# Fourteen written-out loops of a transformer block become loops of the hardware, on one core

## The chip, the core and the metric

The kernel runs on one core of a Trainium2 chip (trn2). The metric is the device time of one execution in microseconds. The program is one launch; everything between its inputs and its output in HBM counts.

## The reference

```python
x = hidden_states                        # (4, 1024, 256): 4096 tokens of width 256
x = x + 0.5 * ffn(layernorm(x))          # 8 experts of inner width 176, 2 per token
x = x + attention(layernorm(x))          # causal, 16 heads of 16, with rotary angles
x = x + 0.5 * ffn(layernorm(x))

# ffn: every token goes to its two likeliest experts
probs = softmax(x @ gate_w.T);  top_w, sel = top_k(probs, 2);  top_w /= sum(top_w)
h = silu(x @ w_gate[e]) * (x @ w_up[e]);  out = sum over its two e of top_w * (h @ w_down[e])
```

Both FFNs use the same weights. All arithmetic is float32 in the reference.

## The kernel before

The 4096 tokens are 32 tiles of 128 (NT = 32). The program is a row of phases with a barrier behind each: setup, first FFN, projection, attention, output, second FFN. In each phase every engine (SP, POOL, DVE, ACT, PE) has a function of its own; they meet only at semaphores, which count up: `eng.wait_ge(sem, n)` holds an engine until the count is n. PE is the matmul engine, DVE and ACT are the vector and the activation engine, POOL is GpSimd, and SP only starts transfers.

An FFN (`ffn_phase`) goes through these stages:

- *Routing.* ACT normalises a tile (`normalise`) and stores it to `xn_dram`, PE turns it and multiplies by the gate, DVE finds the two best experts (`take_max`, `take_index`, `keep_index`). Beside it POOL splits the experts' weights into a high and a low part.
- *Slots.* The 8192 pairs of token and expert are sorted by expert into 71 slot tiles of 128 (SLOT_TILES = 71) with one-hot matrices from DVE and matmuls on PE (L500 to L521, L711 to L719). The result is `token_i` and `pair_i`, 128 x 71 integers: column j holds, for slot tile j, which row of `xn_dram` to fetch and to which row of `y_dram` to write.
- *Expert steps.* For slot tile j POOL gathers 128 rows with an indirect DMA (`gather`, L358), PE turns them (`turn_x`), ACT and DVE split them (`x_high`, `x_low`), PE multiplies by the gate and up weights of the tile's expert (`gate_up`, L738), ACT and DVE make h (`silu`, `h_product`), PE turns h and multiplies by the down weights (`turn_h`, `down`), ACT copies y out of PSUM (`y_copy`, L632), and POOL scatters it with another indirect DMA (`scatter`, L364). POOL's function `step(j, ...)` issues the gather of tile j + 5 and then the scatter of tile j - 2, and all of POOL's order is this list of steps. The expert of a tile is a number that PE loads into a register, so PE has register instructions between its matmuls already.
- *Mixing.* SP loads y back, DVE adds it to x with the tokens' weights (L553).

The attention (`attention_phase`) takes 16 groups, a batch entry and four heads each. In a group PE computes scores twice: a first pass of 48 units, from which DVE takes the row maxima (L1272, L1274), and a second pass of 24 units (L1371), from which ACT takes exponentials (L1339); POOL cuts the triangles (L1253), and PE multiplies by V (L1384). The first pass of the next group is woven into the second pass of this one by a table (`passed_in`).

In the kernel before, all these are Python loops: each engine's program has every tile's instructions written out one behind the other, with constants for every wait, address and index. Two waits that fall on one instruction are split: one stays on it, the other goes to an instruction ahead of it. A wait that is marked with `alone` is always on an instruction of its own.

Of the kernel before, what the change touches and what calls it, by code (L numbers as in the profile page):

```python
# [19 lines left out]
I32 = mybir.dt.int32  # L20
# [134 lines left out]
def ffn_phase(nc, tag, cst, x_sb, rstd, nmr, gate_sb, w_gate, w_up, w_down, xn_dram, y_dram, spare, out):  # L155
# [3 lines left out]
    with Semaphores(nc) as sems, ctx:  # L159
# [74 lines left out]
        pair_i = sb("pair_i", [P, SLOT_TILES], I32)  # L234
        token_i = sb("token_i", [P, SLOT_TILES], I32)

        xg_at = carved[0]
# [40 lines left out]
        owner_summed, owner_copied, owner_ready = sem("owner_summed"), sem("owner_copied"), sem("owner_ready")  # L278
        slots_ready, pool_init = sem("slots_ready"), sem("pool_init")
        gathered = [sem(f"gathered{i}") for i in range(4)]  # L280
        scattered = [sem(f"scattered{i}") for i in range(4)]
# [13 lines left out]
        def expert_steps(eng, step):  # L295


            for j in range(SLOT_TILES + 2):
                step(j, j % 4)
# [8 lines left out]
        def _(sp):  # L308
# [8 lines left out]
            for q in range(4):  # L317
                sp.wait_ge(scattered[q], 16 * len(range(q, SLOT_TILES, 4)))
            for i in range(0, NT // 8):
                for u in range(8):  # L320
                    t = 8 * i + u
                    sp.wait_ge(mixed, t - 7 + 8)
                    sp.dma_start(yb[:, u, :, :].rearrange("p c d -> p (c d)"),
                                 y_dram[bass.ds(t * P * TOPK, P * TOPK), :].rearrange("(p c) d -> p (c d)", c=TOPK)
                                 ).then_inc(y_in[u], 16)
# [8 lines left out]
        def _(pool):  # L334
# [42 lines left out]

            for j in range(-5, SLOT_TILES + 2):
                fixed_step(j)

        @block.vector
        def _(dve):
# [39 lines left out]
            for t in range(8):  # L422
# [6 lines left out]
                if t >= 2:  # L429
                    keep_index(t - 2, t - 2)  # L430
            for i in range(1, NT // 8 - 1):
                for u in range(8):
                    if u % 4 == 0:
                        turn_copies(2 * i + u // 4 + 2, u // 4)
                        logits_copy(2 * i + u // 4 + 1, 1 - u // 4)
                    take_max(i, u)
                    take_index(8 * i + u - 1, (u - 1) % 8)
                    keep_index(8 * i + u - 2, (u - 2) % 8)
# [66 lines left out]
            tiles = cst("count")[:, 0:SLOT_TILES].unsqueeze(1).to_broadcast([P, 4, SLOT_TILES])  # L505
            for i in range(0, TOPK * NT // 16):
                for u in range(4):
# [62 lines left out]
            for u in range(8):  # L570
                mix_step(0, u)
            for i in range(1, NT // 8):
                for u in range(8):
                    mix_step(i, u)
# [9 lines left out]
        def _(act):  # L584
# [28 lines left out]
            for i in range(2):  # L613
                for u in range(8):
                    route(i, u)
            for i in range(2, NT // 8):
                for u in range(8):
                    route(i, u)
# [41 lines left out]
        def _(pe):  # L660
# [34 lines left out]
            for i in range(2):  # L695
                for u in range(8):
                    route(i, u)
            for i in range(2, NT // 8):
                for u in range(8):
                    route(i, u)  # L700
# [9 lines left out]
            pe.sem_inc(one_hot_used, 2)  # L710
            for i in range(0, TOPK * NT // 16):  # L711
                for u in range(4):
# [72 lines left out]

            for i in range(SLOT_TILES // 8):
                eight(i)
# [120 lines left out]
def projection_phase(nc, cst, x_sb, rstd, nmr, v_sb, qkv_hi, qkv_lo, qk_dram, stacks):  # L908
# [3 lines left out]
    with Semaphores(nc) as sems, ctx:  # L912
# [34 lines left out]
        def tiles(eng, step):  # L947


            for t in range(8):  # L950
                step(t, t)
            for i in range(1, NT // 8 - 1):
                for u in range(8):
# [185 lines left out]
def attention_phase(nc, cst, v_sb, stacks):  # L1139
# [6 lines left out]
    with Semaphores(nc) as sems, ctx:  # L1146
# [32 lines left out]
        def groups(eng, group):  # L1179

            group(0, 0)
            for i in range(0, NGR // RING - 1):
                for r in range(RING):
# [264 lines left out]
def output_phase(nc, cst, x_sb, variance, mean, v_sb, wo_hi, wo_lo, out):  # L1448

    ctx = ExitStack()  # L1450
    with Semaphores(nc) as sems, ctx:
# [22 lines left out]
        def tiles(eng, step):  # L1474

            for t in range(8):
                step(t, t % 4)
            for i in range(2, NT // 4 - 1):
                for u in range(4):
# [68 lines left out]
        def _(dve):  # L1548
# [23 lines left out]
            for u in range(8):  # L1572
                step(0, u)
            for i in range(1, NT // 8):
                for u in range(8):
# [141 lines left out]
```

## Time and profile before

| what | us |
|---|---|
| median of 3 runs | 1383.82 |
| lowest and highest | 1373.72, 1384.89 |
| the profiled execution | 1384.89 |
| its span, from the first to the last instruction | 1383.1 |

The profile is of one execution. Its page has the busy time of each engine and the busy share in 40 slices; further views give the busy time in chosen stretches, the instructions in order of time with the idle time ahead of each, and groups of instructions by source line with what ended the idle time ahead of them. "Issue" stands for time in which an engine waited for nothing that the trace shows. PEld is the loading of a matmul's fixed operand, which runs beside PE.

### The profile page before, as it was taken

The numbers are of one execution on the slowest core, as the hardware profiler recorded it, in microseconds if no ns is written. First come the engines' busy times: TensorE is split into PE (matmuls) and PEld (weight loads), VectorE is DVE, ScalarE is ACT, GpSimd is POOL, SyncE is SP. The second block draws the span as 40 slices with busy tenths as digits, with TensorE's granted clock in tenths as the row PEclk, the third lists the DMA queues.
The fourth block names the chain that finished last, engine by engine and source line by source line (L and its number), as shares of the span: only waits on it lengthen the run. The fifth ranks groups of instructions, "written<-read, shape, count | busy, mean of one in ns | idle before, by whom it ended". The sixth has DMA issues, their size and how long they took to land. (4 is left out here: it accounts for less than half of the span.)

```text
span 1383.1 us, 24794 instructions
## 1 busy us (share of the span) xinstructions
PE 1062.0 (77%) x6860; PEld 659.1 (48%) x6860; DVE 902.7 (65%) x2963; ACT 638.1 (46%) x1314; POOL 569.7 (41%) x719
## 2 busy tenths in 40 slices
PE   2847999880593617999999999999987747888860
PEld 1226888870493512333333333333365237888850
DVE  5895344338682529888888888888456994433436
ACT  1502455440382420666666666666765303544530
POOL 1913777770482530222222222222203805777750
PEclk9968999995696865999999999999998878999995
DMA  6701333317044440111111111110003502223329
GB/s 218 218 1 42 97 98 100 98 59 233 11 109 129 132 136 14 49 56 60 57 52 53 58 58 58 56 50 2 2 1 93 156 1 63 91 92 96 97 94 325
DMA packets 86002, 118.06 MB, mean 85 GB/s; under 512 B 13278, under 2 KB 66284, under 8 KB 82672
## 3 DMA queue, kind: packets, MB, share of 16 engines
q1 hardware_dynamic: 59904, 71.36, 16.6%
q0 software_dynamic: 13632, 33.59, 7.8%
q10 hardware_dynamic: 12336, 11.54, 2.5%
q8 instruction: 62, 1.02, 0.3%
q14 instruction: 68, 0.56, 0.1%
HBM read 75.74 MB, written 43.78 MB: 86 GB/s over the span
## 5 line engine op out<-in xcount | busy, mean ns | idle before, releaser
L1339 ACT ACTIVATE a_probs<-a_ps_s 128x1024 f32<-128x1024 f32 (+3 forms) x384 | 294.3, 813 | 186.7 <-PE a_ps_s L1371 183.3
L1253 POOL TENSOR_SCALAR_AFFINE_SELECT a_probs<-a_probs 128x256 f32<-128x256 f32 x256 | 102.5, 406 | 383.4 <-ACT a_probs L1339 380.6
L1272 DVE CUSTOM_DVE_ANT_0 a_unused<-a_ps_m,const_sb 128x128 bf16<-128x128 f32 (+3 forms) x512 | 234.8, 486 | 37.5 <-PE a_ps_m L1356 31.4
L1356 PE MATMUL a_ps_m<-st_k,st_q 98*128 98x512 bf16 (+3 forms) x768 | 225.4, 345 | 38.1 <-PEq L152 26.6
L358 POOL DMA_INDIRECT v_sb<-xn_dram,f_token_i x142 | 145.6, 1026 | 139.1 <-issue 78.0
L1274 DVE TENSOR_REDUCE a_max_a<-a_ps_m 128x1 f32<-128x512 f32 x256 | 175.7, 686 | 14.7 <-PE a_ps_m L1356 13.4
L1371 PE MATMUL a_ps_s<-st_q,st_k 98*128 98x512 bf16 (+3 forms) x768 | 180.0, 328 | 1.5 <-ACT a_probs L1339 1.4
L1356 PEld LDWEIGHTS a_ps_m<-st_k,st_q 98*128 98x128 bf16 x768 | 68.9, 97 | 225.8 <-DVE a_max_a L1274 62.8
L531 DVE TENSOR_TENSOR f_h<-f_ps_gu,f_sg 128x176 f32<-128x176 f32 x142 | 48.5, 342 | 186.4 <-ACT f_sg L637 186.4
L1384 PE MATMUL a_ps_ctx<-a_probs,a_v_st 128*32 128x512 f32 (+3 forms) x1536 | 163.6, 498 | 1.6 <-POOL a_probs L1253 0.9
L364 POOL DMA_INDIRECT y_dram<-v_sb,f_pair_i x142 | 143.9, 1013 | 49.6 <-issue 36.8
L738 PE MATMUL f_ps_gu<-f_gu_hi,f_xT_hi 128*128 x284 | 98.3, 346 | 12.8 <-DVE f_xT_lo L526 11.1
L627 ACT ACTIVATE f_xT_hi<-f_ps_xT 128x256 fp32r<-128x256 f32 x142 | 53.6, 377 | 117.6 <-PE f_ps_xT L728 116.7
L1371 PEld LDWEIGHTS a_ps_s<-st_q,st_k 98*128 98x128 bf16 x768 | 65.1, 98 | 67.6 <-ACT a_probs L1339 40.7
L738 PE MATMUL f_ps_gu<-f_gu_lo,f_xT_hi 128*128 x284 | 95.1, 335 | 0.0
L738 PE MATMUL f_ps_gu<-f_gu_hi,f_xT_lo 128*128 x284 | 94.6, 333 | 0.0
L637 ACT ACTIVATE f_sg<-f_ps_gu 128x176 f32<-128x176 f32 x142 | 45.1, 318 | 105.4 <-PE f_ps_gu L738 105.4
L756 PE MATMUL f_ps_y<-f_dn_hi,f_hT_hi 88*128 x284 | 93.6, 329 | 0.1
L728 PE MATMUL f_ps_xT<-const_sb,v_sb 128*128 128x128 f32 x284 | 60.4, 296 | 37.0 <-DMA v_sb<-xn_dram,f_token_i 36.6
L526 DVE TENSOR_TENSOR f_xT_lo<-f_ps_xT,f_xT_hi 128x256 fp32r<-128x256 f32 x142 | 59.2, 417 | 39.2 <-ACT f_xT_hi L627 38.6
L756 PE MATMUL f_ps_y<-f_dn_lo,f_hT_hi 88*128 x284 | 80.8, 284 | 0.0
L756 PE MATMUL f_ps_y<-f_dn_hi,f_hT_lo 88*128 x284 | 80.3, 283 | 0.0
(181 smaller groups left out, 2104.6 us busy)
## 6 DMA issues: line engine op xcount, KB each, us to landing
v_sb<-y_dram SPq DMA_DIRECT2D x64, 256.0 KB, 3.8
xn_dram<-v_sb ACTq DMA_DIRECT2D x64, 128.0 KB, 3.0
st_q<-qk_dram SPq DMA_DIRECT2D x16, 384.0 KB
st_k<-qk_dram SPq DMA_DIRECT2D x16, 384.0 KB
qk_dram<-p_rT_hi SPq DMA_DIRECT2D x16, 256.0 KB, 3.7
qk_dram<-p_rT_mid SPq DMA_DIRECT2D x16, 256.0 KB, 4.0
qk_dram<-p_rT_lo SPq DMA_DIRECT2D x16, 256.0 KB, 4.5
st_q<-qk_dram SPq DMA_DIRECT2D x16, 256.0 KB
```

The source lines that it names most:

```text
L358: pool.indirect_dma_start(xg[:, slot, :], None, xn_dram, bass.IndirectOffsetOnAxis(ap=token, axis=0), bounds_check=last_token, oob_is_err= ...
L364: pool.indirect_dma_start(y_dram, bass.IndirectOffsetOnAxis(ap=pair, axis=0), y_sb[:, slot, :], None, bounds_check=last_pair, oob_is_err=F ...
L728: mm = pe.transpose(ps_xT[b][:, k, :], xg[:, u, k * P:(k + 1) * P], ident)
L738: mm = pe.matmul(ps_gu[b][:, 0:2 * F], x_part[:, b, k, :], w_part[:, bass.ds(e, 1), k, :].rearrange("p a f -> p (a f)"), start=(n == 1), s ...
L756: mm = pe.matmul(ps_y[b][:], h_part[:, b, c, :], w_part[:, bass.ds(e, 1), c, :].rearrange("p a f -> p (a f)"), start=(n == 1), stop=(n == 6))
L1253: pool.affine_select(out=tri, in_=tri, compare_op=ALU.is_ge, fill=zero, base=0, pattern=[[0, 2], [1, P]], channel_multiplier=-1).then_inc( ...
L1272: dve.tensor_tensor_reduce(unused[:, bank, 0:nk], ps, cst("mask")[:, HALF - nk:HALF], 1.0, NEG, ALU.add, ALU.max, at).then_inc(taken, 1)
L1274: dve.tensor_reduce(at, ps, AX.X, ALU.max).then_inc(taken, 1)
L1339: act.activation(probs[:, s % 4, :, 0:nq], ps_s[s % 2][:, :, 0:nq], ACT.Exp, scale=float(HD) ** -0.5).then_inc(exp_done, 1)
L1356: pe.matmul(ps_m[bank][:, 0:nk], q_st[b][:, h, P * i:P * i + P], k_st[b][:, h, k0:k0 + nk], start=True, stop=True).then_inc(passed, 1)
L1371: mm = pe.matmul(ps_s[s % 2][:, n, 0:nq], k_st[b][:, h, P * j:P * j + P], q_st[b][:, h, q0:q0 + nq], start=True, stop=True)
L1384: mm = pe.matmul(ps_ctx[32 * h:32 * h + 32, q0 - HALF * half:HALF], v_st[b % 2][:, j, h, :], probs[:, (2 * v + h // 2) % 4, h % 2, 0:nq], ...
```

## The change

Fourteen loops of `range` become `Fori` of the same bounds: the engine runs one copy of the body and jumps back to it, with the loop's counter in a register. In the FFNs these are the middle tiles of the expert steps on PE, DVE, ACT and POOL, of routing on DVE, ACT and PE, the one-hot loops on DVE and PE, and mixing on SP and DVE; then the middle of the projection, of the attention (12 of 16 groups, in 3 passes of 4) and of the output phase. The first and last tiles stay written out, since their waits differ. What depends on the tile's number is worked out in registers: counts to wait for, addresses, and indices.

On POOL the expert steps of tiles 4 to 59 become 7 passes of 2 turns of 4 tiles. A turn first copies the turn's four columns of `token_i` and of `pair_i` to one of two fixed places, waits for both copies (`now_ready`), and then issues four gathers and four scatters from there. The diff, cut to its kinds (the nine `for` lines left out change as the last two shown do):

```diff
+        token_now = sb("token_now", [P, 2, 4], I32)
+        pair_now = sb("pair_now", [P, 2, 4], I32)
...
+        now_ready = sem("now_ready")
...
         def expert_steps(eng, step):
-            for j in range(SLOT_TILES + 2):
+            for j in range(8):
+                step(j, j % 4)
+            with eng.Fori(2, SLOT_TILES // 4 - 1) as i:
+                for u in range(4):
+                    step(4 * i + u, u)
+            for j in range(4 * (SLOT_TILES // 4 - 1), SLOT_TILES + 2):
                 step(j, j % 4)
...
         # POOL, expert steps
-            for j in range(-5, SLOT_TILES + 2):
+            LOOPED = 2 * ((SLOT_TILES - 5) // 8 - 1)
+            for j in range(-5, 4):
+                fixed_step(j)
+            with pool.Fori(0, LOOPED // 2) as i:
+                for r in range(2):
+                    turn = 2 * i + r + 1
+                    pool.tensor_copy(token_now[:, r, :], token_i[:, bass.ds(4 * turn + 5, 4)]).then_inc(now_ready, 1)
+                    pool.tensor_copy(pair_now[:, r, :], pair_i[:, bass.ds(4 * turn - 2, 4)]).then_inc(now_ready, 1)
+                    pool.wait_ge(now_ready, 2 * turn)
+                    for u in range(4):
+                        step(4 * turn + u, u, token_now[:, r, u:u + 1], pair_now[:, r, u:u + 1])
+            for j in range(4 * LOOPED + 4, SLOT_TILES + 2):
                 fixed_step(j)
...
         # PE, expert steps
-            for i in range(SLOT_TILES // 8):
+            eight(0)
+            with pe.Fori(1, SLOT_TILES // 8) as i:
                 eight(i)
...
         def groups(eng, group):
             group(0, 0)
-            for i in range(0, NGR // RING - 1):
+            with eng.Fori(0, NGR // RING - 1) as i:
                 for r in range(RING):
                     group(RING * i + r + 1, (r + 1) % RING)
...
         # mixing, DVE
-            for i in range(1, NT // 8):
+            with dve.Fori(1, NT // 8) as i:
                 for u in range(8):
                     mix_step(i, u)
```

POOL in the expert steps of the first FFN, before: gathers (v_sb is the memory they write to) and scatters in turn, here four of each.

```order
L358 DMA v_sb<-xn_dram,f_token_i 128x256
L364 DMA y_dram<-v_sb,f_pair_i 8192x256
L358 DMA v_sb<-xn_dram,f_token_i 128x256
L364 DMA y_dram<-v_sb,f_pair_i 8192x256
L358 DMA v_sb<-xn_dram,f_token_i 128x256
L364 DMA y_dram<-v_sb,f_pair_i 8192x256
```

POOL at the same place in the changed kernel, from one turn's end to the next turn's second scatter (ISA at L394 and L395 are several register operations in one instruction, COPY are the two copies).

```order
L372 DMA y_dram<-v_sb,f_pair_now 8192x256
L394 ISA
L394 COPY f_token_now<-f_token_i 128x4
L395 ISA
L395 COPY f_pair_now<-f_pair_i 128x4
L396 REGISTER_ALU
L821 REGISTER_ALU
L366 DMA v_sb<-xn_dram,f_token_now 128x256
L370 REGISTER_ALU
L372 DMA y_dram<-v_sb,f_pair_now 8192x256
L821 REGISTER_ALU
L366 DMA v_sb<-xn_dram,f_token_now 128x256
```

Between two turns stand two copies and four register instructions; within a turn one register instruction stands ahead of most DMAs. The whole body is 55 instructions.

ACT in the attention, before: the exponentials of four units of one group. In the names of waits, f1_xn_stored1 is the count of scores that PE has finished and f1_xn_stored4 that of products with V (a semaphore's number is used again from phase to phase and keeps its first name here).

```order
L1339 ACTIVATE a_probs<-a_ps_s 128x2x384 [waits f1_xn_stored4,f1_xn_stored1] x2
L1339 ACTIVATE a_probs<-a_ps_s 128x2x256 [waits f1_xn_stored4,f1_xn_stored1] x2
L1339 ACTIVATE a_probs<-a_ps_s 128x2x128 [waits f1_xn_stored4,f1_xn_stored1] x2
```

ACT in the changed kernel, the loop's body at such units.

```order
L1358 REGISTER_ALU
L1360 REGISTER_ALU [waits f1_xn_stored1]
L1361 ACTIVATE a_probs<-a_ps_s 128x2x384 [waits f1_xn_stored4]
L1358 REGISTER_ALU
L1361 ACTIVATE a_probs<-a_ps_s 128x2x384 [waits f1_xn_stored4,f1_xn_stored1]
```

Of each two exponentials, the first now has its wait for the scores on a register instruction ahead of it; the second has a register instruction more and its waits as before. In the attention one pass of the loop is 790 instructions on DVE, 314 on ACT and 206 on POOL; the bodies of the expert steps are 32 instructions on DVE and 40 on ACT.

## Rows read from the trace of the kernel before

**Rows 1.** The page: span, and busy time by engine.

```profile
span 1383.1 us, 24794 instructions
PE 1062.0 (77%) x6860; PEld 659.1 (48%) x6860; DVE 902.7 (65%) x2963; ACT 638.1 (46%) x1314; POOL 569.7 (41%) x719
```

**Rows 2.** Stages: length; busy PE, PEld, DVE, ACT, POOL; clock, DMA share, GB/s.

```profile
30.00:78.00 48.00, 34.21 (x128) 12.57 (x128) 36.51 (x180) 21.56 (x48) 41.44 (x41) 0.92 0.61 178
...
118.00:311.00 193.00, 168.26 (x1136) 153.94 (x1136) 76.65 (x213) 94.37 (x285) 144.65 (x142) 0.94 0.29 88
...
553.00:1016.00 463.00, 451.78 (x3151) 164.85 (x3149) 380.07 (x1285) 306.17 (x416) 110.19 (x271) 1.00 0.14 46
...
1149.00:1342.00 193.00, 167.22 (x1136) 153.68 (x1136) 76.80 (x213) 94.76 (x285) 144.37 (x142) 0.96 0.28 88
1342.00:1383.00 41.00, 0.00 (x0) 0.00 (x0) 25.60 (x64) 0.00 (x0) 0.16 (x1) 0.52 0.90 307
```

**Rows 3.** POOL in order of time (start, duration; idle before), first expert stage.

```profile
253.12 1.03 POOL L358 DMA_INDIRECT v_sb<-xn_dram,f_token_i  x1 [0.30 <-issue]
254.45 1.01 POOL L364 DMA_INDIRECT y_dram<-v_sb,f_pair_i  x1 [0.31 <-issue]
255.77 1.02 POOL L358 DMA_INDIRECT v_sb<-xn_dram,f_token_i  x1 [0.30 <-PE f_ps_xT L728]
257.10 1.02 POOL L364 DMA_INDIRECT y_dram<-v_sb,f_pair_i  x1 [0.31 <-issue]
```

**Rows 4.** POOL's indirect DMAs as groups, with the idle time ahead of them.

```profile
L358 POOL DMA_INDIRECT v_sb<-xn_dram,f_token_i x142 | 145.6, 1026 | 139.1 <-issue 78.0 <-DVE f_token_i L521 47.2 <-PE f_ps_xT L728 8.5
L364 POOL DMA_INDIRECT y_dram<-v_sb,f_pair_i x142 | 143.9, 1013 | 49.6 <-issue 36.8 <-ACT v_sb L632 9.4 <-PE f_ps_xT L728 3.4
```

**Rows 5.** ACT and POOL in order of time, end of the second expert stage.

```profile
1333.69 0.39 ACT L632 ACTIVATE v_sb<-f_ps_y 128x256 f32<-128x256 f32 x1 [0.35 <-PE f_ps_y L756]
...
1334.83 0.99 POOL L364 DMA_INDIRECT y_dram<-v_sb,f_pair_i  x1 [1.16 <-ACT v_sb L632]
...
1335.57 0.39 ACT L632 ACTIVATE v_sb<-f_ps_y 128x256 f32<-128x256 f32 x1 [0.32 <-PE f_ps_y L756]
...
1336.71 0.98 POOL L364 DMA_INDIRECT y_dram<-v_sb,f_pair_i  x1 [0.89 <-ACT v_sb L632]
```

**Rows 6.** POOL's small operations in order of time, start of the projection.

```profile
357.53 0.10 POOL L130 MEMSET p_minus_half<- 128x8 f32 x1
357.71 1.68 POOL L133 TENSOR_TENSOR rstd<-rstd,p_minus_half 128x8 f32<-128x8 f32 x1
359.47 0.20 POOL L134 TENSOR_TENSOR nmr<-nmr,rstd 128x8 f32<-128x8 f32 x1
359.63 1.64 POOL L133 TENSOR_TENSOR rstd<-rstd,p_minus_half 128x8 f32<-128x8 f32 x1
```

**Rows 7.** DMA: queues of instructions (packets, MB, share), and an 8 KB transfer.

```profile
q8 instruction: 62, 1.02, 0.3%
q14 instruction: 68, 0.56, 0.1%
...
st_k<-st_ones SPq DMA_DIRECT2D x8, 8.0 KB, 1.9
```

**Rows 8.** PE's loads in the attention as groups, with the idle time ahead of them.

```profile
L1371 PEld LDWEIGHTS a_ps_s<-st_q,st_k 98*128 98x128 bf16 x766 | 64.8, 98 | 67.3 <-ACT a_probs L1339 40.7 <-issue 7.1
...
L1384 PEld LDWEIGHTS a_ps_ctx<-a_probs,a_v_st 128*32 128x32 f32 x1536 | 30.5, 107 | 43.3 <-issue 33.9 <-ACT a_probs L1339 5.1
```

**Rows 9.** PE's gate and up products in order of time.

```profile
201.27 0.32 PE L738 MATMUL f_ps_gu<-f_gu_hi,f_xT_hi 128*128 x1
201.44 0.32 PE L738 MATMUL f_ps_gu<-f_gu_lo,f_xT_hi 128*128 x1
201.60 0.32 PE L738 MATMUL f_ps_gu<-f_gu_hi,f_xT_lo 128*128 x1
201.75 0.32 PE L738 MATMUL f_ps_gu<-f_gu_hi,f_xT_hi 128*128 x1
```

More of the change, by code:

```diff
@@ L318, in _ @@
                 sp.wait_ge(scattered[q], 16 * len(range(q, SLOT_TILES, 4)))
-            for i in range(0, NT // 8):
+            with sp.Fori(0, NT // 8) as i:
                 for u in range(8):
@@ L430, in _ @@
                     keep_index(t - 2, t - 2)
-            for i in range(1, NT // 8 - 1):
+            with dve.Fori(1, NT // 8 - 1) as i:
                 for u in range(8):
@@ L505, in _ @@
             tiles = cst("count")[:, 0:SLOT_TILES].unsqueeze(1).to_broadcast([P, 4, SLOT_TILES])
-            for i in range(0, TOPK * NT // 16):
+            with dve.Fori(0, TOPK * NT // 16) as i:
                 for u in range(4):
@@ L615, in _ @@
                     route(i, u)
-            for i in range(2, NT // 8):
+            with act.Fori(2, NT // 8) as i:
                 for u in range(8):
@@ L697, in _ @@
                     route(i, u)
-            for i in range(2, NT // 8):
+            with pe.Fori(2, NT // 8) as i:
                 for u in range(8):
@@ L710, in _ @@
             pe.sem_inc(one_hot_used, 2)
-            for i in range(0, TOPK * NT // 16):
+            with pe.Fori(0, TOPK * NT // 16) as i:
                 for u in range(4):
@@ L951, in tiles @@
                 step(t, t)
-            for i in range(1, NT // 8 - 1):
+            with eng.Fori(1, NT // 8 - 1) as i:
                 for u in range(8):
@@ L1477, in tiles @@
                 step(t, t % 4)
-            for i in range(2, NT // 4 - 1):
+            with eng.Fori(2, NT // 4 - 1) as i:
                 for u in range(4):
@@ L1573, in _ @@
                 step(0, u)
-            for i in range(1, NT // 8):
+            with dve.Fori(1, NT // 8) as i:
                 for u in range(8):
```

## The prediction

> **What bounds the kernel now.** I read the page's busy shares first: on this one core no engine bounds the whole, PE is busy for 77% of 1383.1 us, POOL for 41% [rows 1]. So the windows by stage came next, because each stage has its own limit [rows 2]. Three of them hold 849 of the 1383 us: the expert steps of the first FFN (118 to 311), the attention (553 to 1016) and the expert steps of the second FFN (1149 to 1342).
>
> In the two expert stages the reader is to see POOL. It is "busy" only 144.65 of 193 us, yet its timeline has no room: a gather of 1.02 or 1.03 us, a pause of 0.30, a scatter of 1.02, a pause of 0.31, and again [rows 3]. The page lists that pause as idle "until issue" [rows 4], which means that nothing in the trace is waited for. 142 of these DMAs at 1.33 us are 189 of the stage's 193 us. POOL's instruction stream therefore is these stages, and whatever is put into it between two DMAs is paid in full, twice. PE has 168 us of work there, and waits for the gathers.
>
> How long a wait costs on POOL is seen at the end of the stage, where it is late: ACT's copy of y starts at 1333.69 and takes 0.39, so it ends at 1334.08, and POOL's scatter starts at 1334.83, 0.75 us later; the next pair, 1335.57 + 0.39 and 1336.71, gives 0.75 again [rows 5]. A DMA whose wait was over in time starts 0.30 us behind the one before. So about 0.45 us of POOL's preparation normally runs beside the DMA before, and comes into the open when POOL must wait for something just finished.
>
> The attention is close to full on several engines (PE 451.78 and DVE 380.07 of 463 us [rows 2]), with PE's weight loads waiting for ACT and DVE [rows 8]. The last stage, from 1342 on, is one of transfers (DMA share 0.90, DVE 25.6 of 41 us), and a few instructions more on SP or DVE are hidden there.
>
> **The change part by part.** The work of TensorE, the transfers and the numbers stay the same; the straight code becomes loops. That has four effects.
>
> 1. *POOL's turns in the expert stage.* In the loop the place of the indices depends on a register, and the code brings them to a fixed place first: for every four tiles two copies of 128x4, and POOL waits for its own copies (now_ready) ahead of the next gather. The loop has 7 passes of 2 turns, 14 turns in each FFN, 28 in all. Queued behind that wait are the gather (PE waits for it) and the scatter. One turn, from the end of a scatter to the next gather:
> - to the start of the first copy: not shown by a row; between 0.08 (how soon nmr at 359.47 follows rstd, which ends at 359.39) and 0.30 (the pause between DMAs); I take 0.20;
> - first copy to second: 0.16, as from nmr at 359.47 to the next instruction at 359.63 [rows 6];
> - second copy: 0.20, the row of the 128x8 multiplication; a memset of that size takes 0.10 [rows 6];
> - from its end to the gather: 0.75 [rows 5].
> That is 1.31 us where 0.30 stood, so 1.0 us more for a turn, and 28 us for 28. From below: 0.08 + 0.10 + 0.10, then a wait that costs only the 0.08 of POOL's small operations and a prepared DMA (0.30), less 0.30: 0.36, which is 10 us. From above: 0.30 + 0.20 + 0.20 + 0.75, and 0.45 more if the register instructions ahead of the copies don't run beside the scatter, less 0.30: 1.6, which is 45 us. I take 28, because the wait is of the kind that rows 5 show. Cover there is none: PE's slack (193 less 168 us) doesn't make POOL faster.
>
> 2. *Register instructions.* A wait in a loop compares with a register, and each of its values is worked out by an instruction: one or two for each tile or unit on PE, DVE, ACT and POOL. On POOL they stand between DMAs, where some 0.45 us of preparation is hidden under a DMA of 1.0: I cost them at nothing (in the bound above they are the 0.45). On PE they already stand between the gate and up products, one ahead of the matmul at 201.44 and one ahead of that at 201.75; these start 0.17 and 0.15 us behind the matmul before, and the one at 201.60, with nothing ahead of it, 0.16 [rows 9]: nothing again. In the attention's ACT loop half of the exponentials change form: the wait for the scores leaves the ACTIVATE and goes to a register instruction ahead of it, so the ACTIVATE is prepared only when PE is done. 12 units x 12 looped groups are 144 such waits. Each costs 0 to 0.45 us (the difference of rows 5, on another engine), and only where ACT is late; PE's loads at L1371 waited 40.7 of 463 us for it [rows 8], which is little. I take 5 us in all; the ends are 0 and 65. In the routing stages 16 of 32 tiles of each FFN get some such waits on DVE and ACT; these engines are busy 36.51 and 21.56 of 48 us and POOL's splitting of the weights (41.44) runs beside [rows 2]. I take 2 us for each FFN, 4 in all, between 0 and 14 (32 tiles x 0.45).
>
> 3. *Back edges.* Each pass but the first of a loop begins with a jump back. Taken jumps that could lie on the path: 12 on POOL's expert loops, 6 in the one-hot loops, 2 in routing, 1 in the projection, 2 in the attention, 4 in the output stage; DVE's and ACT's 26 in the expert stages lie under POOL. The trace has no jump back in it. It does show that instructions come by DMA, 8.2 KB at a time on one queue (0.56 MB in 68) and 16 KB on the other (1.02 MB in 62); 1.58 MB over the page's 24794 instructions [rows 1] are 64 bytes each, so 8.2 KB are 128 instructions. The nearest row for the price of such a block that isn't there is a transfer of 8 KB, 1.9 us from issue to landing [rows 7]. A body longer than two blocks can't be there when it begins again: that holds for the attention's, 790 instructions on DVE and 314 on ACT. Two jumps there at 1.9 us are 3.8 us. The small bodies (55 on POOL, 32 on DVE, 40 on ACT) I cost at nothing, and 2 us for all other loops together; the other end is the third case below.
>
> The Trainium skill bears on this ("Runtime: NRT & Kernel Launch", on the mechanics of instruction fetch): instructions stream through a small memory with two lines, the fetch ahead is purely sequential, and "a taken branch whose target isn't in the current 2-page window forces a DMA fetch of the target page before execution can continue". It gives 16 KiB for a line; for PE's queue the row agrees, for the other queue it shows 8.2 KB, and the row decides. By that rule the attention's two jumps stall, as I have them, and a small body stalls too where it lies across the edge of a line, which is the third case.
>
> 4. *What goes.* Fewer instructions are loaded (1.58 MB in all, 0.4% of the DMA engines' time [rows 7]). POOL's evenness over more than 100 DMAs [rows 3] shows no stall at the edges of blocks of straight code, so I take no gain. From the other side, the waits put down to "issue" ahead of PE's loads in the attention, 33.9 and 7.1 us [rows 8], are the most that could go.
>
> **The sum.** 28 + 5 + 4 + 3.8 + 2 = 42.8 us. The profiled run took 1384.89 us (span 1383.1, and 1.8 around it) and would become 1427.7; the median shown, 1383.82, lies 1.1 lower, so I say 1427. One per cent, about what a measurement of this kernel can tell from no change, is 14 us.
>
> **Rivals.**
> - *B, turns nearly free.* POOL takes the copies as it takes its small operations, and its own wait costs 0.08: 10 us for the turns and nothing else, 1394, within 1%. For it: POOL's small operations follow each other that closely [rows 6]. Against: a DMA behind a fresh wait took 0.75 in each of the places like rows 5.
> - *C, jumps miss.* Small bodies are not at hand either. POOL's 12 jumps, 1.9 us each, are 23 us; the one-hot, routing, projection and output jumps, 13, are 25 us; together 1475, and 1450 if it holds for half of them. For it: the skill's rule above, and a POOL body of 55 in blocks of 128 has an even chance to lie across an edge. Against: each small body fits into two blocks.
> - *D, not slower.* The idle time of PE's loads under "issue" in the attention is instructions that come in late. In loops 12 of 16 groups would run from what is there: 12/16 of 41 us give 31 us back, 1396, and with B's turns 1378. It decides once it gives back more than 29 us of my 43. For it: 41 us are large and unexplained. Against: a block of PE's queue holds 256 instructions, the whole program has 62 of them, and the waits come again at the same matmuls in every group; the attention's DVE body doesn't fit either.
>
> **How the numbers follow.** My case (A) 0.60, B 0.13, C 0.20, D 0.07. A's own range is 1405 to 1450, by the ends of the turns. The range that should hold 8 in 10 goes down to B (1393) and up to C in full (1474); what is outside are large prices in the attention (the 65 us) and D with cheap turns. Slower by over 1%: A and C, 0.80. Within 1%: B and a part of D, 0.15. Faster: 0.05.
>
> **What would show it.** In the changed kernel's POOL timeline every fourth pair should have two copies of 128x4 and some 1.3 us from scatter to gather, the other pauses should stay at 0.30, and each expert stage should take 207 us where it took 193. Every eighth tile tells A from C: if the turn behind a jump is 1 us or more longer than the one within the body, C holds. If pauses without a turn grow beyond 0.35, register instructions aren't hidden. The attention should take 463 + 9 us, with a gap on DVE at every fourth group. The prediction is wrong if the expert stages stay below 199 us, or if the attention becomes shorter, or longer by over 20.

## The result, and the profile after

The changed kernel takes 1431.41 us (median of 4 runs, 1429.42 to 1432.06) against 1383.43 (4 runs, 1373.72 to 1384.89): a ratio of 1.0363, 95% interval 1.0324 to 1.0401, or 48 us more. A second set, e11 below, gave 1428.21 against 1381.49: 1.0343 (1.0299 to 1.0387). The profile that came with the first set is of an execution with a span of 1498.3 us where the timed ones had 1426 to 1435, so everything here is read from the profile of e11, which has a span of 1426.7.

The page of the changed kernel (e11), to set against [rows 1] and [rows 7]:

```profile
span 1426.7 us, 29320 instructions
...
PE 1082.6 (76%) x6860; PEld 673.4 (47%) x6861; DVE 906.4 (64%) x2963; ACT 643.9 (45%) x1314; POOL 580.2 (41%) x775
...
q8 instruction: 49, 0.80, 0.2%
q14 instruction: 68, 0.56, 0.1%
```

4526 instructions more are executed; the busy ones are the same but for POOL's 56 and one weight load, so all others are of the kinds that the page doesn't count as busy (register work and branches). At the same time the loads of PE's code fall from 62 blocks to 49. POOL's 56 are the two copies of 28 turns. Busy time grows by 20.6 us on PE, 14.3 on PEld, 10.5 on POOL, 5.8 on ACT and 3.7 on DVE. PE has the same matmuls as before, at a lower clock in the expert stages (0.92 in both, where it was 0.94 and 0.96) and at the jumps of the attention.

The same kernel by stage (busy PE, PEld, DVE, ACT, POOL; clock, DMA share, GB/s): the first expert stage, the attention from DVE's first to its last reciprocal, the second expert stage:

```profile
118.00:325.10 207.10, 174.08 (x1136) 159.62 (x1136) 77.28 (x213) 95.74 (x285) 149.46 (x170) 0.92 0.26 82
581.20:1046.50 465.30, 446.48 (x3056) 162.13 (x3054) 368.86 (x1242) 296.65 (x403) 107.57 (x263) 0.99 0.14 44
1178.00:1385.00 207.00, 172.91 (x1136) 159.64 (x1136) 76.36 (x213) 94.80 (x285) 149.69 (x170) 0.92 0.26 82
```

Read between marks that both kernels have: from the first gather to the end of the last scatter the expert stages take 207.2 and 204.6 us where they took 193.0 and 193.3, which is 25.5 us more. From DVE's first RECIPROCAL of the attention to its last (there are 32, two in each group) it is 465.3 us where it was 447.6 (567.7 to 1015.3), 17.7 more. Together 43.2 of the 43.6 us by which the span grew. The other stages differ by up to 2.3 us one by one, some longer and some shorter, and by 0.4 in sum.

POOL of the changed kernel in order of time (start, duration; idle before) at a turn, to set against [rows 3]:

```profile
203.30 1.03 POOL L366 DMA_INDIRECT v_sb<-xn_dram,f_token_now  x1 [0.30 <-issue]
204.64 1.01 POOL L372 DMA_INDIRECT y_dram<-v_sb,f_pair_now  x1 [0.31 <-issue]
205.65 0.20 POOL L394 COPY f_token_now<-f_token_i 128x4 int32 x1
205.78 0.19 POOL L395 COPY f_pair_now<-f_pair_i 128x4 int32 x1
206.83 1.04 POOL L366 DMA_INDIRECT v_sb<-xn_dram,f_token_now  x1 [0.86 <-PE f_ps_xT L749]
208.18 1.01 POOL L372 DMA_INDIRECT y_dram<-v_sb,f_pair_now  x1 [0.31 <-ACT v_sb L653]
209.50 1.03 POOL L366 DMA_INDIRECT v_sb<-xn_dram,f_token_now  x1 [0.30 <-issue]
```

The scatter ends at 205.65 and the gather starts at 206.83: 1.18 us, and the same at all 28 turns (1.18 to 1.20, in sum 33.2). Without a turn it would be 0.30, so the turns cost 24.8 us, which is the 25.5 of the two stages. The pause behind the second copy, 0.86 us, is put down to PE, which had long been done: the wait that counted is the one for POOL's own copies. The register instructions within a turn cost nothing: those pauses stayed at 0.30 and 0.31.

The attention by group, in windows from one reciprocal to the second next, at 670 us an ordinary looped group, then the one in which the loop jumps back for the first time, one behind it, and the one with the second jump:

```profile
670.57:700.11 29.54, 29.08 (x203) 10.77 (x201) 25.81 (x88) 19.13 (x27) 6.98 (x17) 1.00 0.16 55
700.11:735.36 35.25, 31.89 (x203) 11.49 (x201) 26.07 (x90) 19.46 (x27) 6.98 (x17) 0.90 0.18 57
735.36:764.92 29.56, 29.10 (x203) 10.79 (x201) 25.80 (x90) 19.14 (x27) 6.93 (x17) 1.00 0.15 46
824.57:861.26 36.69, 32.15 (x203) 11.53 (x201) 26.05 (x88) 19.46 (x27) 6.98 (x17) 0.91 0.18 57
```

The work of the four is the same (203 matmul records each); the two with a jump are 5.7 and 7.1 us longer, and their granted clock is 0.90 and 0.91 where it is 1.00 elsewhere. The rest of the 17.7 us, some 5, is 0.25 to 0.8 in each of the other looped groups (the kernel before has 29.25 to 29.6). PE in order of time at the first jump shows what happens:

```profile
714.15 0.64 PE L1406 MATMUL a_ps_ctx<-a_probs,a_v_st 128*32 128x256 f32 x8
717.70 1.03 PE L1393 MATMUL a_ps_s<-st_q,st_k 98*128 98x512 bf16 x2 [2.91 <-issue]
718.53 0.63 PE L1378 MATMUL a_ps_m<-st_k,st_q 98*128 98x512 bf16 x1
```

and the windows of the same place (before the pause, the pause, and three stretches behind it) what it leaves:

```profile
699.10:714.70 15.60, 15.15 (x100) 5.24 (x99) 13.86 (x49) 9.18 (x12) 3.13 (x8) 1.00 0.11 43
714.70:717.70 3.00, 0.09 (x4) 0.00 (x1) 0.44 (x2) 0.00 (x0) 0.59 (x2) 0.86 0.31 71
717.70:722.00 4.30, 4.30 (x19) 1.58 (x20) 1.55 (x4) 2.54 (x3) 0.81 (x2) 0.50 0.34 83
722.00:730.00 8.00, 8.00 (x55) 3.14 (x53) 6.26 (x23) 4.22 (x7) 2.44 (x6) 0.89 0.19 70
730.00:760.00 30.00, 29.54 (x207) 10.99 (x210) 26.25 (x88) 19.33 (x28) 6.93 (x17) 1.00 0.15 43
```

PE stands for 2.91 us waiting for nothing that the trace shows. The clock falls while it stands (0.86 on average in the window of the pause). In the 4.3 us behind the pause the granted clock is 0.50 (1.2 GHz), which loses half of them, 2.15; in the next 8 us it is 0.89, which loses 0.88. That makes 5.9 us, and the period is 5.7 longer than its looped neighbours. At this jump half of the price is the pause and half the clock that follows it. PE is busy for 29.1 of the 29.5 us of an ordinary group, so both are paid in full.

### The profile page after: what moved, and what is told of

The parts are those of the page before. It is cut to its first block and busy times, and to the rows that moved or that the text cites. A ratio compares the mean times of both kernels' runs of the same rounds, so it can differ in the third digit from the quotient of the medians.

```text
span 1498.3 us, 29320 instructions
## 1 busy us (share of the span) xinstructions
PE 1103.6 (74%) x6860; PEld 690.9 (46%) x6861; DVE 908.7 (61%) x2963; ACT 637.6 (43%) x1314; POOL 580.6 (39%) x775
## 5 line engine op out<-in xcount | busy, mean ns | idle before, releaser
L1378 PE MATMUL a_ps_m<-st_k,st_q 98*128 98x512 bf16 (+3 forms) x768 | 229.0, 348 | 38.6 <-PEq L152 26.1
L372 POOL DMA_INDIRECT y_dram<-v_sb,f_pair_now x112 | 113.7, 1015 | 93.3 <-ACT v_sb L653 66.4
L366 POOL DMA_INDIRECT v_sb<-xn_dram,f_token_now x112 | 115.9, 1035 | 49.7 <-issue 25.6
L759 PE MATMUL f_ps_gu<-f_gu_hi,f_xT_hi 128*128 x284 | 107.1, 377 | 33.8 <-DVE f_xT_lo L547 17.9
L777 PE MATMUL f_ps_y<-f_dn_hi,f_hT_hi 88*128 x284 | 99.9, 352 | 5.8 <-DVE f_hT_lo L557 3.3
L653 ACT ACTIVATE v_sb<-f_ps_y 128x256 f32<-128x256 f32 x142 | 54.8, 386 | 113.2 <-PE f_ps_y L777 61.0
L767 PE MATMUL f_ps_hT<-const_sb,f_h 128*88 128x128 f32 x284 | 61.3, 301 | 53.9 <-DVE f_h L552 44.3
L759 PE MATMUL f_ps_gu<-f_gu_lo,f_xT_hi 128*128 x284 | 100.8, 355 | 0.0
L759 PE MATMUL f_ps_gu<-f_gu_hi,f_xT_lo 128*128 x284 | 100.5, 354 | 0.0
L547 DVE TENSOR_TENSOR f_xT_lo<-f_ps_xT,f_xT_hi 128x256 fp32r<-128x256 f32 x142 | 59.2, 417 | 55.6 <-ACT f_xT_hi L648 28.8
L777 PE MATMUL f_ps_y<-f_dn_lo,f_hT_hi 88*128 x284 | 85.3, 300 | 0.0
```

What stands on the lines that cost most here:

```text
L366: pool.indirect_dma_start(xg[:, slot, :], None, xn_dram, bass.IndirectOffsetOnAxis(ap=token, axis=0), bounds_check=last_token, oob_is_err= ...
L372: pool.indirect_dma_start(y_dram, bass.IndirectOffsetOnAxis(ap=pair, axis=0), y_sb[:, slot, :], None, bounds_check=last_pair, oob_is_err=F ...
L759: mm = pe.matmul(ps_gu[b][:, 0:2 * F], x_part[:, b, k, :], w_part[:, bass.ds(e, 1), k, :].rearrange("p a f -> p (a f)"), start=(n == 1), s ...
L767: mm = pe.transpose(ps_hT[b][:, c, :], h[:, b, c * FH:(c + 1) * FH], ident)
L777: mm = pe.matmul(ps_y[b][:], h_part[:, b, c, :], w_part[:, bass.ds(e, 1), c, :].rearrange("p a f -> p (a f)"), start=(n == 1), stop=(n == 6))
L1378: pe.matmul(ps_m[bank][:, 0:nk], q_st[b][:, h, P * i:P * i + P], k_st[b][:, h, k0:k0 + nk], start=True, stop=True).then_inc(passed, 1)
```

## The experiments

Two sums had to be taken apart: the expert stages' 25 us (copies, their wait, or the jumps) and the attention's 18 (jumps, register work, and on which engine). Each result is a ratio to the kernel before on the same chip, with its 95% interval. "Written out" means a `range` in place of a `Fori`.

**e1: POOL's copies without any loop.** The kernel before, with POOL's expert steps in turns:

```diff
-            for j in range(-5, SLOT_TILES + 2):
+            for j in range(-5, 4):
+                fixed_step(j)
+            for i in range(0, LOOPED // 2):
+                for r in range(2):
+                    turn = 2 * i + r + 1
+                    pool.tensor_copy(token_now[:, r, :], token_i[:, bass.ds(4 * turn + 5, 4)]).then_inc(now_ready, 1)
+                    pool.tensor_copy(pair_now[:, r, :], pair_i[:, bass.ds(4 * turn - 2, 4)]).then_inc(now_ready, 1)
+                    pool.wait_ge(now_ready, 2 * turn)
+                    for u in range(4):
+                        step(4 * turn + u, u, token_now[:, r, u:u + 1], pair_now[:, r, u:u + 1])
+            for j in range(4 * LOOPED + 4, SLOT_TILES + 2):
```

> The kernel before, with POOL's two copies and the wait for them in every turn of four tiles (28 turns in both FFNs), but every loop still written out. A (the wait is what costs): the turn puts 0.9 to 1.0 us more between a scatter and the next gather, 28 turns give 25 to 28 us, ratio 1.018 to 1.020. B (copies and wait nearly free): at most 10 us, ratio 1.007 or less. A third possibility, that the copies matter only through the loop's register instructions, also gives 1.00 here.

Measured: 1404.06 us, ratio 1.0168 (1.0127 to 1.0209), 23.6 us more. In its trace all 28 turns show 1.10 or 1.11 us from scatter to gather (in sum 30.9), 22.5 us more than 28 pauses of 0.30. The copies and their wait alone, with no loop in the program, cost what the turns cost. The rival in which turns are nearly free falls.

**e2: the same, and POOL's expert steps as a loop.**

```diff
-            for i in range(0, LOOPED // 2):
+            with pool.Fori(0, LOOPED // 2) as i:
```

> As e1_pool_copies, but with POOL's expert steps as hardware loops (6 jumps back in each FFN); all other loops written out. A: jumps and register instructions are hidden under POOL's DMAs, so the same time as e1 within 3 us. C (a small body isn't at hand after a jump): 12 jumps at 1.9 us are 23 us more than e1, ratio about 1.036.

Measured: 1409.19 us, ratio 1.0202 (1.0158 to 1.0245), 5 us above e1, with intervals that overlap. The trace has more to say than the times: its 28 turns take 1.15 to 1.17 us, and the turns behind a jump (every second one) are no longer than those within the body. So POOL's 12 jumps cost nothing that can be seen; a turn is 0.05 longer than in e1, 1.5 us in all, which is taken for its register instructions. The two expert stages together are 3.6 us longer than in e1; what is not at the turns is in POOL's waits elsewhere and was not followed further.

**e8: the copies earlier.** As e1, but the copies for the next turn are issued in the middle of this one, into a ring of four places, so that the wait is met when POOL comes to it:

```diff
+            def bring(turn, now):
+                pool.tensor_copy(token_now[:, now, :], token_i[:, bass.ds(4 * turn + 5, 4)]).then_inc(now_ready, 1)
+                pool.tensor_copy(pair_now[:, now, :], pair_i[:, bass.ds(4 * turn - 2, 4)]).then_inc(now_ready, 1)
+            bring(1, 1)
...
                     pool.wait_ge(now_ready, 2 * turn)
                     for u in range(4):
                         step(4 * turn + u, u, token_now[:, now, u:u + 1], pair_now[:, now, u:u + 1])
+                        if u == 1:
+                            bring(turn + 1, (turn + 1) % 4)
```

> All loops written out, and POOL's two 128x4 copies kept, but those of the next turn are issued in the middle of this turn, into a ring of four, so that the wait at the turn's start is met long before. Copies at the turn's start cost +23.6 us, 0.84 for each of 28 turns. Theory 'the copy's end has to be seen': a gather whose offsets were written just before starts 0.86 us after the second copy began, and this goes away; left are the two copies themselves, 0.15 each: +0.3 to 0.4 per turn, +8 to +12 us. Theory 'any other instruction between two indirect DMAs costs': the copies break POOL's run of indirect DMAs wherever they stand, and it stays at +20 or more. Below +3: the copies hide too.

Measured: 1390.43 us, ratio 1.0041 (1.0014 to 1.0068), 2 to 9 us (the medians differ by 7.5) in place of 23.6. POOL in order of time:

```profile
206.23 1.01 POOL L372 DMA_INDIRECT y_dram<-v_sb,f_pair_now  x1 [0.31 <-issue]
207.25 0.20 POOL L390 COPY f_token_now<-f_token_i 128x4 int32<-128x4 int32 x1
207.37 0.19 POOL L391 COPY f_pair_now<-f_pair_i 128x4 int32<-128x4 int32 x1
207.72 1.05 POOL L366 DMA_INDIRECT v_sb<-xn_dram,f_token_now  x1 [0.15 <-POOL f_pair_now L391]
```

The copies take as long as before, but the gather now starts 0.15 us behind the second one, not 0.78: from scatter to gather it is 0.48 at these places, 0.18 more than the pause of 0.30. The two copies are worth 0.18 us a turn, the wait for them, just after they were issued, 0.63. So the first theory has the cause right, and its 0.3 to 0.4 us for the copies themselves was too much.

**e3: only the attention looped,** all five engines; everything else as in the kernel before.

```diff
-            for i in range(0, NGR // RING - 1):
+            with eng.Fori(0, NGR // RING - 1) as i:
```

> The kernel before with only the attention's groups as a loop on all engines (2 jumps back). A: 4 us for the two jumps and 5 for the moved waits, ratio 1.004 to 1.010. The profile of the changed kernel, with group periods of 29.6 to 29.9 us where 29.25 stood and two longer gaps, says up to 17 us, 1.012. D (instructions come in late in straight code): 31 us shorter, ratio 0.978.

Measured: 1401.81 us, ratio 1.0147 (1.0105 to 1.0188), 21.4 us more, where my sum had 8.8 for the attention. From the first to the last reciprocal it is 467.5 us, 19.9 more, with periods of 37.6 and 37.0 at the two jumps. The pauses on PE are 2.82 and 2.64 us, put down to "issue"; at the first jump a second one of 1.17 us follows.

**e4: all loops but POOL's expert steps,** which stay as before.

> The changed kernel with POOL's expert steps written out as before, without copies or waits for them; the other 13 loops stay hardware loops. A: what is left is attention, routing and the rest, 10 to 18 us, ratio 1.007 to 1.013. C: the jumps of DVE, ACT and PE in the expert stages stall too, as the changed kernel's profile shows (2 us at every fourth tile, some 60 us in all), ratio 1.03 or more.

Measured: 1399.71 us, ratio 1.0125 (1.0080 to 1.0170), 19.3 us more. That is no more than e3 alone, so the twelve other loops are worth about nothing. Case C had taken some 60 us for stalls in the expert stages from the first profile, of the long execution; here these stages take 196.0 and 191.8 us, where the kernel before has 193.0 and 193.3. With e2 it adds up to 28.8 + 19.3 = 48, the whole difference, so nothing shows that the two parts act on one another.

**e5 and e6: whose jump it is.** In e5 the attention is a loop on PE alone, in e6 on DVE, ACT, POOL and SP but not on PE:

```diff
+            def four(i):
+                for r in range(RING):
+                    group(RING * i + r + 1, (r + 1) % RING)
+            if eng is nc.tensor:
+                with eng.Fori(0, NGR // RING - 1) as i:
+                    four(i)
+            else:
+                for i in range(0, NGR // RING - 1):
+                    four(i)
```

> The attention's passes are a loop on TensorE alone (two jumps); the other engines have them written out, and so has everything else. With all engines looped the attention cost +21 us (1401.8 against 1380.4). Theory 'TensorE's jump': PE stands still for two pauses of 2.8 us at its jump and then runs at the half clock, some 7.5 to 8 us for each jump, and each looped group is 0.3 to 0.6 us longer: this kernel shows most of it again, +14 to +21 us, group periods of 37 to 38 us in place of 29.3 at both jumps. Theory 'whichever engine jumps': DVE or ACT is late as well, since the waits (DVE 4.13 us, ACT 4.09 us, both for PE) hide that they were late themselves: then PE alone gives clearly less, +5 to +10.

> The counterpart: the attention's passes are loops on every engine but TensorE. Theory 'TensorE's jump': within 3 us of the kernel before, no group period above 31 us, TensorE's granted clock at 1.00 through the stage. Theory 'whichever engine jumps': +8 to +15 us, with periods of 33 us or more at the groups where the others jump. If the longer looped groups (0.3 to 0.6 us each) belong to the moved DMA issues and waits of the other engines, those stay here, some 4 us.

Measured: e5 1402.3 us, ratio 1.0122 (1.0092 to 1.0152); e6 1394.67 us, ratio 1.0079 (1.0056 to 1.0102). Both cost, so "PE's jump alone" falls. Neither theory holds as a whole: e5 (17 us by its ratio, 19 by the medians) lies where the first had it and not at the 5 to 10 of the second, e6 (11 us) where the second had it. The page of e5 and then that of e6 have these lines for PE's code (q8) and for that of the other engines (q14):

```profile
q8 instruction: 70, 1.15, 0.4%
q14 instruction: 68, 0.56, 0.1%
```

```profile
q8 instruction: 62, 1.02, 0.3%
q14 instruction: 76, 0.62, 0.1%
```

In these two the looped engines' code is loaded more often than when it is written out (62 and 68 in [rows 7]), though the program is shorter. In e5's trace PE has its pauses (2.94 and 2.48 us, "issue") and DVE waits for PE. In e6 it is the other way round. DVE of e6 in order of time at its first jump:

```profile
700.08 0.69 DVE L1287 CUSTOM_DVE_ANT_0 a_unused<-a_ps_m,const_sb 128x512 bf16<-128x512 f32 x1
700.69 0.08 DVE L1287 DVE_READ_ACCUMULATOR2_ANT a_max_a<- 128x1 f32 x1
703.38 0.69 DVE L1289 TENSOR_REDUCE a_max_a<-a_ps_m 128x1 f32<-128x512 f32 x1 [2.61 <-issue]
705.68 0.29 DVE L1287 CUSTOM_DVE_ANT_0 a_unused<-a_ps_m,const_sb 128x128 bf16<-128x128 f32 x1 [1.61 <-issue]
```

and PE of the same kernel, which now waits for DVE:

```profile
701.90 0.45 PE L1371 MATMUL a_ps_m<-st_k,st_q 98*128 98x128 bf16 x2
704.13 0.28 PE L1371 MATMUL a_ps_m<-st_k,st_q 98*128 98x256 bf16 x1 [1.78 <-DVE a_max_a L1289]
704.25 0.49 PE L1386 MATMUL a_ps_s<-st_q,st_k 98*128 98x384 bf16 x2
706.04 0.61 PE L1371 MATMUL a_ps_m<-st_k,st_q 98*128 98x512 bf16 x1 [1.30 <-DVE a_max_b L1287]
```

PE's clock falls here too, to a mean of 0.60 from 704.1 to 709.8. So the engine that pauses need not be PE. The attention is 13.7 us longer in e5 and 15.2 in e6 but only 19.9 in e3 with both: a likely reading is that the pauses of two engines that jump at about the same time overlap. And the looped groups without a jump are 29.4 to 29.9 us in e6 and 29.25 to 29.6 in e5: these 4 to 5 us are not PE's.

**e12: ACT, POOL and SP alone.**

```diff
-            if eng is nc.tensor:
+            if eng is not nc.tensor and eng is not nc.vector:
```

> The attention's passes as a loop on ACT, POOL and SP alone; TensorE and DVE have them written out. With DVE looped as well it was +11 us (ratio 1.0079), and the two long periods (35.3 and 34.7 us) began with pauses of 2.61 and 1.61 us on DVE at its own jump. Theory 'only an engine without slack pays for its jump' (ACT is busy 19 of 29.3 us of a group, POOL 7, DVE 26, TensorE 29): within 3 us of the kernel before, no period above 31 us. Theory 'every engine's jump costs its pause': at least one period of 31 us or more, +4 to +8. If the 0.3 to 0.6 us of each looped group come from DVE's calculated addresses, they are gone here too; if from SP's and POOL's loads and waits, the periods stay at 29.5 to 29.9.

Measured: 1382.8 us, ratio 1.0006 (0.9984 to 1.0027). The attention takes 447.7 us as in the kernel before, and the window of the group at the first jump is an ordinary one:

```profile
681.85:711.46 29.61, 29.05 (x203) 10.55 (x201) 25.67 (x90) 19.14 (x27) 6.95 (x17) 1.00 0.17 56
```

By subtraction from e6 both the pauses and the 4 us of the other groups come with DVE's loop (DVE alone was not run, so it may need the others' beside it for the 4 us). That ACT's exponentials have their waits on a register instruction costs nothing here. Nor do these loops load more code: the page has 64 blocks on the queue that DVE, ACT and POOL share, where the kernel before has 68 and e6 76.

**e7: one jump in place of two.** The first pass of four groups is written out, the loop has two passes, on all engines:

```diff
-            with eng.Fori(0, NGR // RING - 1) as i:
+            for r in range(RING):
+                group(r + 1, (r + 1) % RING)
+            with eng.Fori(1, NGR // RING - 1) as i:
```

> The attention looped on all engines, but with its first pass of four groups written out: eight looped groups and one jump, in place of twelve and two. If the cost is the jump's, it falls from +21 us to +9 to +12 (one period of about 37 us, at the groups after the eighth); if it were the looped body as such (registers, calculated addresses), it would fall by a third only, to +14. If it is something that comes once (entering the loop), it stays at +18 or more.

Measured: 1389.13 us, ratio 1.0048 (1.0031 to 1.0064), less than each theory gave. The attention takes 455.4 us, 7.8 more: one period of 34.5 us at the jump, one of 30.4 at the entry of the loop, and a little in the other looped groups. PE's pause at the jump is 3.06 us. The jump is what counts, but its price is not one number: 4 to 8 us over the jumps of e3, e4, e7 and e11; how the pauses of the engines meet may decide it, which was not tried by itself.

**e9: loops of one pass.**

```diff
-            with eng.Fori(0, NGR // RING - 1) as i:
-                for r in range(RING):
-                    group(RING * i + r + 1, (r + 1) % RING)
+            for i0 in range(0, NGR // RING - 1):
+                with eng.Fori(i0, i0 + 1) as i:
+                    for r in range(RING):
+                        group(RING * i + r + 1, (r + 1) % RING)
```

> The attention on all engines as three loops of one pass each: calculated addresses and register waits stay as in the looped attention, and each pass ends in a compare-and-branch that is not taken and an unconditional branch to the instruction behind it; no engine jumps back. Looped in one piece it cost +21 us, of which 16 to 17 stand in the two periods at the jumps back and 4 to 5 in the longer looped groups. Theory 'the jump back to code that has to be fetched again': the two long periods go, +3 to +6 us is left. Theory 'any taken branch drops what was fetched ahead': the periods at the two borders stay near 34 to 38 us, +18 to +24 in all. Theory 'it is the calculated addresses': the same +18 to +24, but spread over all looped groups.

Measured: 1380.65 us, ratio 0.9998 (0.9974 to 1.0022), and 447.5 us in the attention. One premise of that expectation was wrong: with a single pass the counter is known, and the program has constants again in place of register work (the span has 24839 instructions, 45 more than before, where e3 has 27114). So it doesn't tell jumps from register work, and none of its three theories was put to the test as meant. The 45 instructions fit three loops' ends on five engines; if these are the branches forward to the next instruction, such branches cost nothing. With e7, where one long period went with one jump, and the pauses, which stand at the passes' borders, that leaves the jump back as the cause of the long periods.

**e10: the twelve small loops alone.**

> The twelve loops outside the attention and POOL's expert steps, alone: the projections, the routing, the slots, the mix, PE's expert steps and the output; attention and POOL written out. By the runs so far (+19.3 for these with the attention, +21.4 for the attention alone) they cost nothing: within 4 us of the kernel before. My prediction had 6 us for them (routing 4, the rest 2), and the rival in which every jump misses had 25. In the expert stage PE's jumps show a pause of 1.5 us at every eighth tile, which POOL's pace of 2.65 us per tile hides; if it did not hide them, 14 jumps would give +21.

Measured: 1386.39 us, ratio 1.0030 (1.0007 to 1.0053), 1 to 7 us. PE does pause at each of its jumps in the expert stage; PE of e10 in order of time:

```profile
228.29 0.42 PE L746 MATMUL f_ps_gu<-f_gu_hi,f_xT_hi 128*128 x1 [1.49 <-issue]
```

It is 1.5 us at every eighth tile. The stages hardly show it, since POOL sets the pace there: 195.1 and 192.0 us, 0.7 more in sum than before. The page's lines for the code are

```profile
q8 instruction: 41, 0.67, 0.2%
q14 instruction: 55, 0.45, 0.1%
```

so here loops do save loads. From 163 to 226 us, three passes of PE's loop, its queue carries no block at all, and in the kernel before four. One pass of this body is 369 instructions of PE in the trace, more than the 256 of one block.

**e11: the changed kernel again.**

> The changed kernel once more, unchanged, since its first profile was of an execution 67 us longer than its timed ones. By the sum of its parts (attention 21, POOL's turns 23.6, POOL's loop 5 or less, the other loops 0) it is +46 to +50 us, 1427 to 1433, and a span of about 1428 in the profile: each FFN's expert stage 11 to 14 us longer, 28 pauses of 1.1 to 1.2 us between a turn's last scatter and the next gather, two attention periods of 34 to 38 us in place of 29.3.

Measured: 1428.21 us, ratio 1.0343 (1.0299 to 1.0387), with the profile shown above. The expectation held, and its second expert stage (11.3 us) and its attention (17.7) are at the low end of it.

## Why the prediction was right, and where it was not

The sum had 42.8 us; the trace of e11 shows 43.6 more in the span, and the medians differ by 47 to 48. That the total came out is partly luck: one term was too small by a factor of three, and three were too large.

*The turns: 28 us, measured 24.8.* Right in kind. The wait for POOL's own copies, not the copies, is the price (e1 and e8). By its own steps: from the scatter to the first copy I had 0.20 and it is 0; copy to copy 0.16 and 0.13; the second copy 0.20 and 0.19; from its end to the gather 0.75, from [rows 5], and 0.86. Reading what a DMA behind a fresh wait costs at the one place where POOL was late was the step that carried the forecast. Rival B took POOL's small operations as its guide, whose wait costs next to nothing; e1 rules it out.

*Moved waits in the attention: 5 us, measured 4 to 5, on another engine.* I had put them on ACT's exponentials. e12 shows ACT's at nothing and e6 leaves them to DVE's loop. The size was right, the engine was not, so this term came out by luck; whether it is DVE's waits or its other register work was not separated.

*The attention's two jumps: 3.8 us, measured 12.8 (5.7 + 7.1).* This is the step that was mis-sized. I priced a jump at one transfer of 8 KB, 1.9 us [rows 7], on DVE. The runs show 2.5 to 3.1 us on PE, 4.1 and 4.3 at the second jump of e11 and e4, 2.6 and then 1.6 on DVE, and behind the pause a stretch at the half clock that costs about as much again. Of that second part the prediction had nothing: [rows 2] show a clock of 1.00 in the attention, and I took it as given.

*Routing 4 us and other loops 2: measured 0 in the stages of e11, 1 to 7 in the times of e10.* That fits the cover that I named, POOL's splitting of the weights, and POOL's pace in the expert stage; no run took the cover away.

*Register instructions on POOL and on PE in the expert stage: nothing,* and so it is, but for 0.05 us at each turn on POOL.

*Rival C* is answered in two halves. POOL's jumps cost nothing (e2: turns with and without a jump are equal). PE's small jumps do pause, for 1.5 us (e10), and cost nothing for lack of anyone who waits. *Rival D* falls: no idle time of PE's loads came back, and the attention became longer.

That PE's code is loaded anew at the jumps of the attention is shown by counts and by time. Between the first and the last reciprocal PE's queue carries 24 blocks in the kernel before, 28 in e7 with one jump, and 32 in e3, e4, e5 and e11 with two. A loop of four groups saves no block, and each jump adds four of PE's. The other queue is less plain: 27 before, 34 in e3 and e6, 36 in e7 with its one jump, 42 in e4 and e11, and 22 in e12, so there the blocks do not go with the number of jumps.

In time, each of the nine pauses of PE at a jump of the attention (e3, e4, e5, e7, e11) has a block of its code that starts within 0.25 us of the pause's start. These are the lines of PE's queue for the two pauses of e11, 714.7 to 717.7 and 838.7 to 843.4 us:

```profile
q8 instruction: 1, 0.02, 2.1%
...
q8 instruction: 2, 0.03, 4.3%
```

In seven of the nine there is one block. It takes 0.89 to 1.47 us, the pause 2.48 to 3.06, longer where the block takes longer, and from the end of the block to the next matmul it is 1.71 to 1.82 us every time. The two long pauses (4.33 us in e4 and 4.09 in e11, both at the second jump) have two blocks of 1.5 to 2.2 us, and 2.2 and 2.7 us behind the last of them. So the load is a part of the pause, and what stands behind it is near the 1.5 us that PE's small body shows with no load at all. What these 1.5 to 1.8 us are made of is open, and so is why two blocks come at once in e4 and e11. In straight code PE loads blocks too, and between these two marks the kernel before has no pause of PE over 1 us.

By the rule that the prediction quoted from the Trainium skill ("Runtime: NRT & Kernel Launch", instruction fetch mechanics), a taken branch whose target is outside the window forces a fetch before execution goes on; the trace agrees for the bodies of the attention. The prediction took from it that a small body stalls too where it lies across the edge of a block. PE's body of 369 instructions must lie across one, and no block is loaded for it between 163 and 226 us: that inference does not hold here.

No version of the loops was faster than the kernel before. Those that cost nothing measurable are the attention on ACT, POOL and SP (e12), which saves 4 of 130 blocks of code, and its loops of one pass (e9), which save none. The small loops (e10) and the earlier copies (e8) cost 0.3% and 0.4%, and weren't joined in one kernel.

## What to carry to other kernels

Before a loop replaces written-out code, ask on which engine the body runs without slack: a jump back to one of the large bodies here cost 2.5 to 4.3 us on PE, and nothing that could be seen on ACT and POOL, which wait anyway. If PE stands still because of it, add the time at the lower clock behind the pause, about 3 us at the one jump where it was worked out. And an engine that writes its own DMA's indices should write them a few operations ahead: here 0.63 of 0.81 us per turn was the wait for a copy just issued.

## What was not expected of the hardware

- In a pause of 2.9 us PE's granted clock fell from 1.00 to 0.50 (1.2 GHz). It was 0.50 in the 4.3 us behind the pause, with a mean of 0.89 in the next 8, in a stage where it had been 1.00. In e6 PE's own pauses were only 1.78 and 1.30 us, and the clock still fell, to a mean of 0.60 over 5.7 us.
- A jump of PE's took 1.5 us also where its queue loaded no code for three passes; where it loaded one block, the pause was the block's time and 1.6 to 1.9 us more. 12 jumps of POOL's took nothing beside DMAs of 1.0 us.
- A loop can load more code than the program written out: 70 blocks of PE's in place of 62 (e5).
